# A fused attention, expert and reaction layer: the order of the start, LoRA's rounding in three pieces, and the loads

## The chip, the core and the metric

The kernel runs on one core of a Trainium2 chip. The metric is the device time of one execution in microseconds, the median of several. The engines of the core work side by side and meet at semaphores: TensorE (PE) multiplies, VectorE (DVE), ScalarE (ACT) and GpSimd (POOL) work on elements, SyncE (SP) issues transfers, and ScalarE can issue some too. Every engine runs its own instructions in the order in which they are written.

## The reference

There are 8 items of 512 tokens with 256 features, and four layers that each add to x:

```python
# 0: scores, masked softmax over the tokens (3 kinds of mask), pooled and divided by the count
attn_in = jnp.tanh(jnp.einsum('bsd,da->bsa', hidden, W1) + b1)
scores = jnp.einsum('bsa,a->bs', attn_in, v)
p = jax.nn.softmax(masked_scores, axis=-1)
pooled = jnp.einsum('bjl,bld->bjd', p, hidden) / cnt[..., None]
# 1: a 256x256 matrix chosen by category
x = x + einsum('bti,bio->bto', x, selected_W) + selected_b
# 2: an MLP 256 -> 1024 -> 256 with relu; wi and wo carry a common and an expert LoRA of rank 16 (8 experts)
# 3: a reaction-diffusion term with neighbours along tokens and along features
du_dt = zX * lap_x + zY * lap_y + zR * y * (1.0 - y)
```

## The kernel before

**Arithmetic.** Every large product is made of three passes of TensorE: each operand is split into a rounded part (`_hi`, by ScalarE) and a remainder (`_lo`, by VectorE or GpSimd), and `split_matmul` (L332) multiplies hi by hi (L334), lo by hi (L335) and hi by lo (L336).

**Item by item.** The loop runs over the 8 items b; `step(b)` on each engine does the MLP of item b and, in between, the attention and layer 1 of item n = b + 1. `hidden(b, k)` and `output(b, k)`, k from 0 to 7, are the MLP's two halves: PE writes a bank `rb`, ScalarE takes its relu (`relu_hidden`, L738), VectorE makes the remainder (`split_hidden`, L1046), and `output` sums into `ob`. Steps 0 and 1 and the last two are written out; the others are a loop. All of the order is fixed by hand, in five streams that wait on each other's semaphores.

**LoRA.** For each item the common and the expert rows are in `la_raw` and `lb_raw`, `la` with 256 + 1024 columns, `lb` with 1024 + 256. `round_lora(n, g)` (ScalarE, L725) and `split_lora(n, g)` (VectorE, L1012) make `la` and `lb` of them in two groups: group 0 is what the fold into wi needs, group 1 (1024 columns of `la`, 256 of `lb`) what the fold into wo needs. `fold` (PE, L472) multiplies them: L486 for wi, L491 for wo; folds 0, 1, 4, 5 are of wi and 2, 3, 6, 7 of wo. `add_w` (L1035) adds a fold to the weights as `w_sum`, ScalarE (L745) and GpSimd (L1227) split the sum.

**Attention.** `project` (L338) and `tanh` make scores of two items at once, `score` (L349) turns them to columns. For items 0 and 1 the running maxima are made by VectorE in the start: `scan_before`, `scan_behind`, `join_maxima` (L942 to L969) write `rowmax`. PE spreads them (`logits`, L421; `spread_blocks`, L374; `spread_rows`, L379), ScalarE takes exponentials (`exps`, L667; `spread_e`, L689; `spread_coef`, L682), and `pool_block` sums. `finish_x1` (L997) divides by the sum times `cnt` and writes `x1n`; `turn` (L457) transposes it, `layer1` multiplies it with the category's matrix.

**The start.** PE runs idle products on zeros (`keep_warm`, L543) where it would stand still: 18 at first, 3, then 12. `counts_by_block` (L912, four instructions L916) makes `cnt` and stands behind the coefficients. GpSimd's `split_h(0)` (L1240) follows ScalarE's `h_hi`. The tables cb and cf and the scalars z are issued on ScalarE's queue, the rest on SP's; `load_xT(b)` from b = 4 waits for `proj_mm`, since it writes where an earlier one was.

Of the kernel before, what the change touches and what calls it, by code (L numbers as in the profile page):

```python
# [30 lines left out]
F = 1024  # L31
# [39 lines left out]
def build(nc, xT_d, xn_d, cf_d, cb_d, masks_d, nbr_d, typeq_d, types_d, ids_d, z_d, w1_d, b1v_d, wc_d, bc_d, wi_d, wo_d,  # L71
          la_common_d, la_expert_d, lb_common_d, lb_expert_d, out_d):
    with ExitStack() as ctx:
# [120 lines left out]
        LORA = [(slice(0, D), slice(0, F)), (slice(D, D + F), slice(F, F + D))]  # L194
# [34 lines left out]
        def _(sp):  # L229
# [34 lines left out]
            load_xT(1)  # L264
            load_xn(0, 0)
# [39 lines left out]
            def step(b, l3=True, left=True):  # L305
# [25 lines left out]
        def _(pe):  # L331
# [217 lines left out]
            keep_warm(18)  # L549
# [5 lines left out]
            keep_warm(12)  # L555
# [8 lines left out]
            fold(0, FOLDS[0])  # L564
            pool_block(0, 2)
            pool_block(0, 3)
            fold(0, FOLDS[1])
            for j in range(J):
                turn(0, j)
            project(2)  # L570
            layer1(0)
            fold(0, FOLDS[2])
            fold(0, FOLDS[3])
            score(2)
            project(3)

            def step(b, slot):
                n = b + 1
                hidden(b, 0)
                first = isinstance(b, int) and b == 0  # L580
                hidden(b, 1)
# [71 lines left out]
        def _(act):  # L653
# [71 lines left out]
            def round_lora(n, g):  # L725
# [3 lines left out]
                need(act, s["fold_mm"], NFOLD * n - 2 + 2 * g)  # L729
                for i, cols in enumerate(LORA[g]):  # L730
                    part, raw = ((la, la_raw), (lb, lb_raw))[i]
# [34 lines left out]
            act.dma_start(cb[:, :], cb_d).then_inc(s["ld_cb"], 16)  # L766
            act.dma_start(cf[:, :], cf_d).then_inc(s["ld_cf"], 16)
            act.dma_start(z[:, :, :], z_d).then_inc(s["ld_z"], 16)
# [15 lines left out]
            round_lora(0, 1)  # L784
            split_w(0, 0)
            split_x1(0)
            split_w(0, 1)
            tanh(2)
            bias_x2(0)
            split_w(0, 2)  # L790
            split_w(0, 3)
# [4 lines left out]
            def step(b, last=False, h_left=True):  # L796
                n = b + 1
                first = isinstance(b, int) and b == 0
                relu_hidden(b, 0)
                if not first and not last:  # L800
                    round_lora(n, 0)
                relu_hidden(b, 1)
                if first:
# [626 lines left out]
```

## Time and profile before

| what | us |
|---|---|
| median of 3 runs | 291.69 (291.45 to 292.18) |
| the profiled execution | 293.73 |
| its span, first to last instruction | 291.9 |
| PE busy | 279.8 (96%) |
| VectorE busy | 228.1 (78%) |
| GpSimd busy | 190.3 (65%) |
| ScalarE busy | 171.3 (59%) |
| mean granted clock of TensorE | 0.986 |

The busy times are of the profiled execution. A matmul's end is modelled, and matmuls overlap, so PE's share is not a share of its peak: a steady matmul of 512 columns starts 0.23 us behind the one before it. Times in rows are microseconds from the first instruction.

### The profile page before, as it was taken

How to read it: one execution, taken by the hardware profiler on the slowest of the kernel's cores; microseconds unless marked ns; L12 is line 12 of the kernel's file. 1: busy time of each engine (PE TensorE's matmuls, PEld its weight loads, DVE VectorE, ACT ScalarE, POOL GpSimd, SP SyncE). 2: the span in 40 equal slices, each digit the busy share in tenths (PEclk: the TensorE clock that was granted, in tenths of full speed). 3: DMA queues.
4: the chain of work that ended last, by engine and by line, in shares of the span. 5: the costliest groups of instructions: out<-in, count | busy, mean ns of one | idle time of the engine just before them, and what ended most of it. 6: DMA issues, size and time to landing. Idle time of an engine off the chain costs nothing.

```text
span 291.9 us, 4999 instructions
## 1 busy us (share of the span) xinstructions
PE 279.8 (96%) x1365; PEld 214.6 (74%) x1365; DVE 228.1 (78%) x357; ACT 171.3 (59%) x300; POOL 190.3 (65%) x159
## 2 busy tenths in 40 slices
PE   7979999999999999999999999999999999999995
PEld 2435567888767877788778878787888878888762
DVE  1757957989969797879798787979797979875565
ACT  2227487755595577665775569366855776455212
POOL 1313365666889945994599639983799459935802
PEclk9978999999999999999999999999999999999999
DMA  7999560060213222151206131603232230012012
GB/s 222 225 297 394 171 145 1 6 157 0 74 36 93 71 94 89 31 133 73 81 29 162 38 108 36 152 10 108 72 89 72 82 98 0 0 75 72 0 72 74
DMA packets 15687, 27.32 MB, mean 94 GB/s; under 512 B 4676, under 2 KB 9284, under 8 KB 15414
## 3 DMA queue, kind: packets, MB, share of 16 engines
q1 hardware_dynamic: 14804, 26.82, 31.8%
q10 hardware_dynamic: 866, 0.29, 0.4%
q8 instruction: 9, 0.15, 0.2%
q14 instruction: 8, 0.07, 0.1%
HBM read 19.23 MB, written 4.19 MB: 80 GB/s over the span
## 4 chain that ended last, share of the span: by engine, by line
PE 78%; DVE 8%; issue 5%; ACT 4%; DMA 3%; ACTq 1%; DVEq 0%
PE rb L334 9%; PE rb L336 9%; PE rb L335 9%; PE ob L334 8%; PE ob L335 8%; PE ob L336 8%; PE xb L334 4%; PE xb L335 4%; PE xb L336 4%; PE tb L491 3%; DMA cb<-cb_dram 3%; PE tb L457 2%; PE tb L486 2%; DVE lb L1017 2%; PE xb L406 1%
## 5 line engine op out<-in xcount | busy, mean ns | idle before, releaser
L1046 DVE SCALAR_TENSOR_TENSOR hid_lo<-rb,hid_hi 128x512 fp32r<-128x512 f32 x64 | 43.9, 685 | 31.3 <-ACT hid_hi L738 30.9
L738 ACT ACTIVATE hid_hi<-rb 128x512 fp32r<-128x512 f32 x64 | 38.0, 594 | 45.2 <-PE rb L336 44.7
L1227 POOL TENSOR_TENSOR wo_lo<-w_sum,wo_hi 128x512 fp32r<-128x512 f32 x32 | 41.0, 1303 | 30.9 <-ACT wo_hi L745 30.9
L1227 POOL TENSOR_TENSOR wi_lo<-w_sum,wi_hi 128x512 fp32r<-128x512 f32 x32 | 42.1, 1338 | 28.6 <-ACT wi_hi L745 28.5
L334 PE MATMUL ob<-hid_hi,wo_hi 128*128 128x512 f32 x128 | 52.0, 406 | 0.4
L334 PE MATMUL rb<-x_hi,wi_hi 128*128 128x512 f32 x128 | 50.9, 398 | 0.0
L335 PE MATMUL ob<-hid_lo,wo_hi 128*128 128x512 f32 x128 | 50.2, 392 | 0.0
L336 PE MATMUL ob<-hid_hi,wo_lo 128*128 128x512 f32 x128 | 50.0, 391 | 0.0
L336 PE MATMUL rb<-x_hi,wi_lo 128*128 128x512 f32 x128 | 49.9, 390 | 0.0
L335 PE MATMUL rb<-x_lo,wi_hi 128*128 128x512 f32 x128 | 49.9, 390 | 0.0
L334 PEld LDWEIGHTS ob<-hid_hi,wo_hi 128*128 128x128 f32 x128 | 24.1, 188 | 6.6 <-issue 2.0
L334 PEld LDWEIGHTS rb<-x_hi,wi_hi 128*128 128x128 f32 x128 | 24.1, 188 | 6.3 <-DVE w_sum L1040 0.8
L336 PEld LDWEIGHTS ob<-hid_hi,wo_lo 128*128 128x128 f32 x128 | 24.0, 188 | 5.3
L336 PEld LDWEIGHTS rb<-x_hi,wi_lo 128*128 128x128 f32 x128 | 24.0, 188 | 5.2
L745 ACT ACTIVATE wo_hi<-w_sum 128x512 fp32r<-128x512 f32 x32 | 19.1, 629 | 14.8 <-DVE w_sum L1040 14.8
L335 PEld LDWEIGHTS rb<-x_lo,wi_hi 128*128 128x128 f32 x128 | 24.1, 188 | 4.7
L335 PEld LDWEIGHTS ob<-hid_lo,wo_hi 128*128 128x128 f32 x128 | 24.1, 189 | 4.0
L1017 DVE SCALAR_TENSOR_TENSOR la<-la_raw,cf,la 128x256 fp32r<-128x256 f32 (+1 forms) x16 | 23.6, 1472 | 2.6 <-ACT la L732 2.5
L1243 POOL TENSOR_TENSOR h_lo<-xn,h_hi 128x1024 fp32r<-128x1024 f32 x8 | 19.5, 2443 | 4.8 <-ACT h_hi L657 4.8
L1040 DVE SCALAR_TENSOR_TENSOR w_sum<-tb,wi 128x512 f32<-128x512 f32 x30 | 19.8, 681 | 1.7 <-PE tb L486 1.6
L1040 DVE SCALAR_TENSOR_TENSOR w_sum<-tb,wo 128x512 f32<-128x512 f32 x32 | 20.5, 681 | 0.0
L745 ACT ACTIVATE wi_hi<-w_sum 128x512 fp32r<-128x512 f32 x32 | 18.8, 627 | 2.5 <-DVE w_sum L1040 2.5
(169 smaller groups left out, 563.5 us busy)
## 6 DMA issues: line engine op xcount, KB each, us to landing
scratch<-xT_dram SPq DMA_DIRECT2D x8, 512.0 KB, 9.4
xn<-xn_dram SPq DMA_DIRECT2D x8, 512.0 KB, 5.4
out_dram<-scratch SPq DMA_DIRECT2D x7, 512.0 KB, 2.6
x_next<-x SPq DMA_DIRECT2D x14, 224.0 KB, 2.5
la_raw<-la_expert_dram SPq DMA_DIRECT2D x8, 320.0 KB, 4.0
lb_raw<-lb_expert_dram SPq DMA_DIRECT2D x8, 320.0 KB, 4.8
wc_raw<-wc_dram SPq DMA_DIRECT2D x8, 256.0 KB, 2.6
wi<-wi_dram SPq DMA_DIRECT2D x1, 1024.0 KB, 13.4
```

The costliest lines, as they stand in the source:

```text
L334: pe.matmul(out, w_hi, x_hi, start=first, stop=False)
L335: pe.matmul(out, w_hi, x_lo, start=False, stop=False)
L336: return pe.matmul(out, w_lo, x_hi, start=False, stop=last)
L457: mm = pe.transpose(tb_[:, c, j * P:(j + 1) * P], x1n[:, j, c * P:(c + 1) * P], cf[:, CF_ID:CF_ID + P])
L491: mm = pe.matmul(to[:, k * D:(k + 1) * D], la[:, D + kf * P:D + (kf + 1) * P], lb[:, F:F + D], start=True, stop=True)
L738: act.activation(hid_hi[:, k % 2, :], rb[k % 2][:, :], ACT.Relu).then_inc(s["hid_hi_done"], 1)
L745: act.activation(wfold(FOLDS[i], "hi"), w_sum[:, i % WS, :], ACT.Copy).then_inc(s["w_hi_done"], 1)
L1017: v.scalar_tensor_tensor(out=part[:, cols], in0=raw[:, cols], scalar=cf[:, CF_LO + i:CF_LO + i + 1], in1=part[:, cols].bitcast(F32), op0=A ...
L1040: v.scalar_tensor_tensor(out=w_sum[:, i % WS, :], in0=fold_bank(n, i)[:, :], scalar=LORA_ALPHA, in1=wfold(FOLDS[i], "raw"), op0=ALU.mult, ...
L1046: v.scalar_tensor_tensor(out=hid_lo[:, k % 2, :], in0=rb[k % 2][:, :], scalar=0.0, in1=hid_hi[:, k % 2, :].bitcast(F32), op0=ALU.max, op1= ...
L1227: pool.tensor_tensor(wfold(FOLDS[i], "lo"), w_sum[:, i % WS, :], wfold(FOLDS[i], "hi").bitcast(F32), ALU.subtract).then_inc(s["w_lo_done"], 1)
L1243: pool.tensor_tensor(h_lo[:, :, 0:D], xn[:, ds(n & 1, 1), :, 0:D].rearrange("p o j d -> p (o j) d"), h_hi[:, :, 0:D].bitcast(F32), ALU.sub ...
```

## The change

1. In the start, `counts_by_block` goes ahead of the scans. cb and cf are issued on SP behind xT(1), z behind the first LoRA load. `split_h(0)` on GpSimd waits for `rowmax`. `keep_warm` has 16 at first, and the 12 become 3, then 5 behind the first scan, then 6 behind the second.
2. VectorE makes x1 directly behind the coefficients; LoRA's parts, the folds and `add_w` follow. On PE the turns, project(2) and then the folds of wi stand ahead of layer 1, project(3) behind it; the folds of wo and score(2) come behind hidden(0, 0). `reaction` goes to the end of step 0.
3. All xT are issued ahead of wo; in the loop `load_xn` is issued ahead of `load_lora`, and in the start the expert's LoRA rows come behind xT(3).
4. LoRA has three pieces: group 1 is `lb`'s 256 columns and the first 512 of `la`, and a new group 2 has the last 512 of `la`. Folds 2 and 3 wait for group 1, fold 6 for group 2. Group 2 stands on ScalarE behind the fifth relu, on VectorE behind the two `add_w` that read folds 2 and 3.
5. In step 1, `spread_in`, `spread_coef` and `spread_e` go ahead of the work on folds 6 and 7.

```diff
-        LORA = [(slice(0, D), slice(0, F)), (slice(D, D + F), slice(F, F + D))]
+        LORA = [[("la", slice(0, D)), ("lb", slice(0, F))],
+                [("lb", slice(F, F + D)), ("la", slice(D, D + F // 2))],
+                [("la", slice(D + F // 2, D + F))]]
+        NLORA = 5
...
             load_xT(1)
+            sp.dma_start(cb[:, :], cb_d).then_inc(s["ld_cb"], 16)
+            sp.dma_start(cf[:, :], cf_d).then_inc(s["ld_cf"], 16)
             load_xn(0, 0)
...
-            load_lora(0)
             load_xT(2)
             load_xT(3)
+            load_lora(0)
+            sp.dma_start(z[:, :, :], z_d).then_inc(s["ld_z"], 16)
             load_wc(0, 0)
             sp.dma_start(wi[:, :, :], wi_d).then_inc(s["ld_wi"], 16)
+            for b in range(XR, B):
+                load_xT(b)
             sp.dma_start(wo[:, :, :], wo_d).then_inc(s["ld_wo"], 16)
-            load_xT(4)
-            load_xT(5)
-            load_xT(6)
             load_xn(1, 1)
-            load_xT(7)
...
                 if i in (0, 2):
-                    pe.wait_ge(s["lora_done"], 4 * n + i + 2)
+                    pe.wait_ge(s["lora_done"], lora_count(n, i // 2) + 2)
+                elif i == 6:
+                    pe.wait_ge(s["lora_done"], lora_count(n, 2) + 1)
...
-            keep_warm(18)
+            keep_warm(16)
...
-            keep_warm(12)
+            keep_warm(3)
+            pe.wait_ge(s["srow_step"], 1)
+            keep_warm(5)
+            pe.wait_ge(s["srow_step"], 2)
+            keep_warm(6)
             logits(0)
...
             relu_hidden(b, 0)
+                if first:
+                    split_w(b, 2)
+                    split_w(b, 3)
...
                 if first:
+                    round_lora(n, 0)
                     split_w(b, 4)
                     split_w(b, 5)
-                    round_lora(n, 0)
...
+                if isinstance(b, int) and b == 1:
+                    spread_coef(1)
+                    spread_e(n)
                 split_w(b, 6)
                 split_w(b, 7)
...
             blocked_rows()
+            counts_by_block()
...
+                if second:
+                    spread_in(1)
                 add_w(b, 6)
                 add_w(b, 7)
...
                 add_w(n, 3)
+                split_lora(n, 2)
...
                 finish_x3(b)
+                if first:
+                    reaction()
...
+            pool.wait_ge(s["rowmax_done"], 1)
             split_h(0)
```

On VectorE in the start, from the end of the coefficients, before (`cnt` is the counts, `la` and `lb` are LoRA's, `x1n` is x1, `w_sum` a folded weight, L1024 the remainder of x1):

```order
L984 SCALAR_TENSOR_TENSOR coef<-coef_raw,cf,coef 128x512
L916 SCALAR_TENSOR_TENSOR cnt<-cnt_a,cf,cnt_b 128x8 x4
L1017 SCALAR_TENSOR_TENSOR la<-la_raw,cf,la 128x256
L1017 SCALAR_TENSOR_TENSOR lb<-lb_raw,cf,lb 128x1024
L1001 TENSOR_TENSOR den<-xb,cnt 128x2
L1004 RECIPROCAL den<-den 128x2
L1008 SCALAR_TENSOR_TENSOR x1n<-xb,den,xn 128x256 x2
L874 COPY scol<-rb 128x12x2
L1040 SCALAR_TENSOR_TENSOR w_sum<-rb,wi 128x512
L1001 TENSOR_TENSOR den<-xb,cnt 128x2
```

and now:

```order
L999 SCALAR_TENSOR_TENSOR coef<-coef_raw,cf,coef 128x512
L1016 TENSOR_TENSOR den<-xb,cnt 128x2
L1019 RECIPROCAL den<-den 128x2
L1023 SCALAR_TENSOR_TENSOR x1n<-xb,den,xn 128x256 x2
L889 COPY scol<-rb 128x12x2
L1034 SCALAR_TENSOR_TENSOR la<-la_raw,cf,la 128x256
L1016 TENSOR_TENSOR den<-xb,cnt 128x2
L1019 RECIPROCAL den<-den 128x2
L1023 SCALAR_TENSOR_TENSOR x1n<-xb,den,xn 128x256 x2
L1034 SCALAR_TENSOR_TENSOR lb<-lb_raw,cf,lb 128x1024
```

The four counts are gone from here, LoRA's first group stands behind the first and behind the second pair of x1n, and both w_sum come later still.

On VectorE in step 1, between the fourth and the sixth split of the MLP (`hid_lo`), before:

```order
L1046 SCALAR_TENSOR_TENSOR hid_lo<-rb,hid_hi 128x512
L1017 SCALAR_TENSOR_TENSOR la<-la_raw,cf,la 128x1024
L1017 SCALAR_TENSOR_TENSOR lb<-lb_raw,cf,lb 128x256
L1046 SCALAR_TENSOR_TENSOR hid_lo<-rb,hid_hi 128x512
L1001 TENSOR_TENSOR den<-xb,cnt 128x2
L1004 RECIPROCAL den<-den 128x2
L1008 SCALAR_TENSOR_TENSOR x1n<-xb,den,xn 128x256 x2
L1040 SCALAR_TENSOR_TENSOR w_sum<-tb,wo 128x512 x2
L1046 SCALAR_TENSOR_TENSOR hid_lo<-rb,hid_hi 128x512
```

and now:

```order
L1063 SCALAR_TENSOR_TENSOR hid_lo<-rb,hid_hi 128x512
L1034 SCALAR_TENSOR_TENSOR lb<-lb_raw,cf,lb 128x256
L1034 SCALAR_TENSOR_TENSOR la<-la_raw,cf,la 128x512
L1063 SCALAR_TENSOR_TENSOR hid_lo<-rb,hid_hi 128x512
L1016 TENSOR_TENSOR den<-xb,cnt 128x2
L1019 RECIPROCAL den<-den 128x2
L1023 SCALAR_TENSOR_TENSOR x1n<-xb,den,xn 128x256 x2
L1057 SCALAR_TENSOR_TENSOR w_sum<-tb,wo 128x512 x2
L1034 SCALAR_TENSOR_TENSOR la<-la_raw,cf,la 128x512
L1063 SCALAR_TENSOR_TENSOR hid_lo<-rb,hid_hi 128x512
```

`lb` and half of `la` stand where all of `la` stood; the other half of `la` stands between the two w_sum and the sixth split. The same holds in every step.

## Rows read from the trace of the kernel before

**Rows 1.** The span in 40 slices: PE's busy tenths, its granted clock.

```profile
PE   7979999999999999999999999999999999999995
PEclk9978999999999999999999999999999999999999
```

**Rows 2.** Waits of PE: us in total, times, longest us.

```profile
PE tb L491 <- DVE lb L1017: 2.2, 6, 0.7
```

**Rows 3.** The chain that ended last, in the start: start us, us, what.

```profile
2.63 7.64 DMA cb<-cb_dram
...
25.67 0.48 DVE la L1017
```

**Rows 4.** Timeline of the scans: start, us, engine, line, tiles [idle before].

```profile
10.37 0.37 DVE L887 TENSOR_SCALAR blocked<-cb,own 128x4 f32<-128x4 bf16 x1 [0.60 <-DMA cb<-cb_dram]
...
12.28 1.22 DVE L948 TENSOR_TENSOR_SCAN x<-tb,caps 96x512 f32<-96x512 f32 x1
...
14.65 1.50 DVE L967 TENSOR_TENSOR x<-x 96x512 f32<-96x512 f32 x1
...
13.25 2.35 POOL L1243 TENSOR_TENSOR h_lo<-xn,h_hi 128x1024 fp32r<-128x1024 f32 x1 [1.84 <-ACT h_hi L657]
```

**Rows 5.** Timeline from the maxima to layer 1, PE and VectorE.

```profile
16.98 1.33 PE L421 MATMUL xb<-rowmax,sel_f 128*128 128x512 f32 x2 [1.86 <-DVE rowmax L968]
...
19.67 2.05 PE L379 MATMUL tb<-rowmax,sel_f 128*128 128x512 f32 x2
...
22.68 2.87 PE L345 MATMUL rb<-scratch,w 128*64 128x512 f32 x8
...
24.60 1.03 DVE L916 SCALAR_TENSOR_TENSOR cnt<-cnt_a,cf,cnt_b 128x8 f32<-128x8 f32 x4
...
26.07 1.28 DVE L1017 SCALAR_TENSOR_TENSOR lb<-lb_raw,cf,lb 128x1024 fp32r<-128x1024 f32 x1
...
28.20 0.39 PE L334 MATMUL xb<-h_hi,p_hi 128*128 128x258 f32 x1 [0.29 <-DVE x1n L1008]
...
31.17 1.94 PE L345 MATMUL ob<-scratch,w 128*64 128x512 f32 x8
...
33.45 0.47 PE L334 MATMUL xb<-x_hi,wc_hi 128*128 128x512 f32 x1 [0.35 <-issue]
```

**Rows 6.** A window: us, busy of five engines, granted clock, DMA share, GB/s.

```profile
17.78:24.60 6.82, 6.82 (x24) 2.85 (x24) 2.33 (x6) 4.44 (x11) 0.87 (x2) 0.50 1.01 397
```

**Rows 7.** Timeline of VectorE in step 0, the later maxima.

```profile
66.23 0.67 DVE L967 TENSOR_TENSOR scratch<-scratch 96x512 f32<-96x512 f32 x1
```

**Rows 8.** Timeline of steps 0 and 1: two outputs, a split.

```profile
52.43 0.47 PE L334 MATMUL ob<-hid_hi,wo_hi 128*128 128x512 f32 x1
...
74.97 0.69 DVE L1046 SCALAR_TENSOR_TENSOR hid_lo<-rb,hid_hi 128x512 fp32r<-128x512 f32 x1 [0.41 <-ACT hid_hi L738]
...
79.43 0.47 PE L334 MATMUL ob<-hid_hi,wo_hi 128*128 128x512 f32 x1
```

**Rows 9.** Timeline of steps 1 and 4 around LoRA's second group.

```profile
90.52 0.74 PE L491 MATMUL tb<-lb,la 128*128 128x256 f32 x4 [0.69 <-DVE lb L1017]
...
180.68 2.45 DVE L1017 SCALAR_TENSOR_TENSOR la<-la_raw,cf,la 128x1024 fp32r<-128x1024 f32 x1 [0.24 <-ACT la L732]
183.06 0.68 DVE L1017 SCALAR_TENSOR_TENSOR lb<-lb_raw,cf,lb 128x256 fp32r<-128x256 f32 x1
...
183.87 0.74 PE L491 MATMUL tb<-lb,la 128*128 128x256 f32 x4 [0.34 <-DVE lb L1017]
...
186.51 2.56 POOL L1227 TENSOR_TENSOR wi_lo<-w_sum,wi_hi 128x512 fp32r<-128x512 f32 x2
...
189.51 1.04 PE L457 MATMUL tb<-cf,x1n 128*128 128x128 f32 x8
```

**Rows 10.** Timeline of step 1: w_sum of folds 6 and 7, carry.

```profile
79.21 1.27 DVE L1040 SCALAR_TENSOR_TENSOR w_sum<-tb,wo 128x512 f32<-128x512 f32 x2
...
82.18 0.64 PE L406 MATMUL xb<-xn,e 128*32 128x258 f32 x8 [0.68 <-ACT e L689]
```

More of the change, by code:

```diff
@@ L570, in _ @@
             project(2)
+            fold(0, FOLDS[0])
+            fold(0, FOLDS[1])
             layer1(0)
-            fold(0, FOLDS[2])
-            fold(0, FOLDS[3])
-            score(2)
             project(3)
@@ L580, in step @@
                 first = isinstance(b, int) and b == 0
+                if first:
+                    fold(b, FOLDS[2])
+                    fold(b, FOLDS[3])
+                    score(2)
                 hidden(b, 1)
@@ L728, in round_lora @@
                     act.wait_ge(s["ld_lora"], 2 * 16 * (n + 1))
-                need(act, s["fold_mm"], NFOLD * n - 2 + 2 * g)
-                for i, cols in enumerate(LORA[g]):
-                    part, raw = ((la, la_raw), (lb, lb_raw))[i]
+                need(act, s["fold_mm"], NFOLD * n - (0 if g else 2))
+                for name, cols in LORA[g]:
+                    part, raw, i = (la, la_raw, 0) if name == "la" else (lb, lb_raw, 1)
                     act.activation(part[:, cols], raw[:, cols], ACT.Copy,
@@ L784, in _ @@
             round_lora(0, 1)
+            round_lora(0, 2)
+            split_x1(0)
+            tanh(2)
             split_w(0, 0)
-            split_x1(0)
             split_w(0, 1)
-            tanh(2)
             bias_x2(0)
-            split_w(0, 2)
-            split_w(0, 3)
             tanh(3)
@@ L830, in step @@
                 relu_hidden(b, 4)
+                round_lora(n, 2)
                 split_w(n, 0)
@@ L1010, in finish_x1, with split_lora @@
                                            op1=ALU.add).then_inc(s["x1_done"], 1)
-            def split_lora(n, g):
-                for i, cols in enumerate(LORA[g]):
-                    part, raw = ((la, la_raw), (lb, lb_raw))[i]
-                    v.wait_ge(s["lora_hi_done"], 4 * n + 2 * g + i + 1)
+            def split_lora(n, g, places=(0, 1)):
+                for at, (name, cols) in enumerate(LORA[g]):
+                    if at not in places:
+                        continue
+                    part, raw, i = (la, la_raw, 0) if name == "la" else (lb, lb_raw, 1)
+                    v.wait_ge(s["lora_hi_done"], lora_count(n, g) + at + 1)
                     v.scalar_tensor_tensor(out=part[:, cols], in0=raw[:, cols], scalar=cf[:, CF_LO + i:CF_LO + i + 1],
@@ L1137, in step @@
                 second = isinstance(b, int) and b == 1
+                split_hidden(b, 0)
                 if first:
+                    v.wait_ge(s["ld_wo"], 16)
+                    add_w(b, 2)
+                    add_w(b, 3)
+                    scores_in(2)
                     fill_rows(m3)
-                split_hidden(b, 0)
                 if not first and not last:
@@ L1162, in step @@
                     scan_before(1)
-                if second:
-                    spread_in(1)
                 split_hidden(b, 2)
@@ L1201, in step @@
                 finish_x3(b)
+                if first:
+                    reaction()
             step(0)
@@ L1286, in _ @@
             split_wc(0)
-            for i in range(4):
+            for i in range(2):
                 split_w(0, i)
             split_h(1)
+            for i in range(2, 4):
+                split_w(0, i)
             selectors()
```

31 lines of the change are left out of this document (11 added, 20 removed).

## The prediction, made before the run

> **What bounds the kernel now.** I read the page first: PE is busy in nearly every slice, and the slices that are not full are the first four, two of which also show a granted clock of 0.7 and 0.8 [rows 1]. So the kernel is a TensorE stream of fixed work behind a start of about 33 us in which PE waits. The waits of PE, by total, name what is left beyond the start: `tb` (the fold of LoRA into wo) waits for VectorE's L1017 six times, 2.2 us in total, the longest 0.7 us [rows 2]; the one other wait of the loop with an engine's name is L406's for ScalarE's `e`, 0.68 us in step 1 [rows 10]. The order of the loop and the start are therefore two separate sums.
>
> In the start, the chain of waits runs through the landing of `cb`, VectorE's scans and maxima, PE at the low clock, the coefficients, and then four `cnt` instructions and two of LoRA on VectorE before x1 [rows 3, 5]. The windows show the granted clock: 0.50 (1.2 GHz) from 17.78 to 24.60 [rows 6], 1.00 on both sides of it. Just before it fell PE had stood idle for 1.86 us, until the row maxima at 16.98 [rows 5].
>
> **The start, part by part.** All times are of the profiled execution.
>
> Loads and counts. Now cb and cf are issued on SP behind both xT(0) and xT(1), ahead of xn(0), and no longer on ACT. cb is 133 KB behind the 1 MB of xT, which at this start's rates is in before 8, so I take 9.0, and cf soon after. cb landed at 2.63 + 7.64 = 10.27 before [rows 3]. VectorE finishes its counts at 9.8, just before L887 (10.37, after a wait of 0.60) [rows 4]. `blocked` then starts 0.6 earlier, but the four `cnt` instructions (1.07 with their links, from 24.60 to 25.67 [rows 5]) now stand ahead of the scans. The scan starts at 9.8 + (12.28 - 10.37) + 1.07 = 12.8, where it was 12.28: 0.5 later. Bounds: with cb in at 8 the same, since counts() bounds it; with cb no earlier than before and cf only with xn(0), about 12, another 0.55 later.
>
> h_lo. POOL's split_h(0), 2.35 us from 13.25, now waits for the row maxima. L967 beside it took 1.50; L967 in the later group, which started when POOL was idle, took 0.67 [rows 4, 7]. Gain 0.83; the bound on the other side is 0. From the scan to PE's first matmul on the maxima it was 16.98 - 12.28 = 4.70 [rows 4, 5], now 3.87: at 16.6, 0.4 earlier. The moved instruction then ends at 18.9 and its reader, the first pool_block, starts after 22: hidden. The Trainium skill (SBUF — State Buffer, "SBUF: two separate sides") says that VectorE with two SBUF inputs and GpSimd take a shared port pair in turn, each for a whole instruction; the two lengths of L967 fit that.
>
> The clock. keep_warm is split 3, 5, 6, the 5 released by the first scan and the 6 by the second, so that PE idles 0.7 us near 13.5 and hardly at all until 16.6. I expect no low level at 17.78. What that is worth, from rows at either level: L379 took 2.05 and should take about 1.0; the six small L374 and L375 some 0.4 less; the projection 2.87 against 1.94 [rows 5]. On the path to the coefficients are L379 and the small ones, 1.4 us, of which ScalarE's exponentials hide a little; coef should be ready at 22.7; it was ready at 24.6, when VectorE turned to `cnt`, so 1.9 in all. The projection ends at 22.5, so it does not hold pool_block back. If the clock falls all the same, the projection ends at 24.5 and pool_block starts then, 1.0 earlier than before (22.68 + 2.87 = 25.55).
>
> x1 directly behind the coefficients. `cnt` 1.07, `la` 0.48 and `lb` 1.28 leave the path between coef and x1 [rows 3, 5]. Two of pool_block's blocks take 1.1 us: VectorE starts x1 at 24.0 where it started at 27.3, behind `lb`, and x1n 0 and 1 are done at 25.2. Late next is score(1): ScalarE rounds LoRA (1.6 us) before tanh(1), so score(1) runs 24.4 to 25.4, and blocks 2 and 3 start at 25.4 where they started at 28.20. The x1n of blocks 2 and 3 end at 27.8, the turns at 28.1, project(2), with xT(5) landed, at 30.0. The `lb` part now stands between x1n and split_x1, 27.8 to 29.1, while ScalarE waits for the turns until 28.1 and writes x_hi until 29.2, so it costs nothing there. x_lo is done at 30.5, the two folds beside it. layer1 starts at 30.5, 2.95 before 33.45 [rows 5].
>
> To the first hidden. layer1 2.75, project(3) 1.9: PE is at hidden(0,0) at 35.2. add_w, ScalarE's and POOL's two halves of wi (1.3 each) now start only after x_lo: w_sum 31.2 and 31.9, wi_lo 33.2 and 34.5. x2_lo of the second half is ready at 35.2. So three chains end within 0.7 us of each other; I count 0 for them. The two folds of wo and score(2) moved behind hidden(0,0) without a change in length; they cover the third LoRA piece. The shift of 2.95 us stands.
>
> The load order. wo is now issued behind xT(6) and xT(7), which wait for project(1), so near 23.6 us instead of 11.44; behind 2 MB at 400 GB/s (the rate of the window [rows 6]) it lands near 32, and its reader add_w(0,2) comes at 39. The wait on SP stands ahead of xn(1) and the masks too; their readers come at 36.6 and later. LoRA's expert rows land behind xT(2) and xT(3), at about 21, needed at 21.9: 0.9 us of cover, the smallest of the start.
>
> Step 0. The LoRA rows of item 1 still land near 42.5, since their issue waits for the last split at 37.2; round_lora(1,0) is now ahead of two split_w. ScalarE reaches the third relu near 48.7 and VectorE its split near 49.4, where PE needs it 2.95 us earlier than 52.43: 49.5 [rows 8]. Cost 0; up to 0.5 the other way.
>
> **The loop.** In a steady step PE stands 0.34 us before L491, plus 0.1 of issue, because VectorE does la (2.45) and then lb (0.68) first [rows 9]. Now lb comes first and only half of la: 180.4 + 0.7 + 1.2 = 182.3, before PE arrives at 183.37. The wait goes: 0.4 in each of four steps; at 90.52 the wait is 0.69, so 0.75; in step 6 it is shorter, so 0.25 [rows 9, 2]. The other half of la comes behind add_w 2 and 3: 0.7 to 1.3 us on VectorE. There VectorE is 1.2 us earlier than it was, so finish_x1(n,1) is no later. In step 1 spread_in moves ahead of two w_sum (1.27 us), so `e` comes 1.2 earlier and the wait of 0.68 at L406 goes, another 0.75 with its share of issue; but reaction() at the end of step 0 adds 0.8 to VectorE, of which 0.41 falls into its idle time before 74.97, and the hidden split before output(1,1), for which PE's instruction at 79.43 already stands 0.3 late, moves by 0.4 [rows 8, 10]. xn ahead of LoRA on SP: xn needs nothing late; LoRA is issued some 3 us later and lands 7 us before use. Loop: 1.6 + 0.75 + 0.25 + 0.75 - 0.4 = 2.95.
>
> **Sum.** 2.95 + 2.95 = 5.9 on an execution of 293.73 (span 291.9 and 1.8 around it): 287.8. The median of the runs, 291.69, is 2.0 less than the profiled execution; some of that may be a clock that fell later or less there, and then that part of the gain isn't theirs. With the whole gain it is 285.8, without the clock's 1.3 it is 287.1. I take 286.3.
>
> **Rivals.**
> 1. The clock falls as before, or a little later, beside the pool blocks. For it: the idle stretch near 13.5 remains and many of the kept-warm instructions are only moved. Against: the stretch just before the fall is filled. Start 1.7 instead of 2.95: 287.1 to 287.6.
> 2. The loop's gain is eaten: the wait moves from L491 to the turns (L457), because the third LoRA piece stands before finish_x1(n,1), or to hid_lo. For it: VectorE is without idle time from 61 to 74 us. Start alone: 288.7.
> 3. Slower: the same third piece, at its worst. If it runs beside POOL's wi_lo (2.56 for two from 186.51 [rows 9]) it takes 1.3 and not 0.7, and if the first half does not end earlier because it too is stretched, x1n comes 1.3 later and the turn at 189.51, which has 0.5 to spare, waits 0.8 to 1.3 in each of seven steps: up to 9 us. It decides from 6 us on, that is 0.85 a step; at 1.3 a step 295. The rule of the Trainium skill above (same page and section) speaks for it, since both instructions read two SBUF inputs.
> 4. The move of cb and cf to the queue with 1 MB ahead delays them. DMA: Bandwidth & Descriptors, "Queues, rings and completion order" in the Trainium skill says that an engine takes queue rows in turn, which would serve small loads on a row of their own sooner. This trace rather shows the small row waiting: 7.6 us for 133 KB [rows 3]. At the bound, 0.55 on the forecast; in the range.
>
> **Chances.** Forecast 0.50 (285.2 to 287), rival 1 0.25, rival 2 0.14, rival 3 0.06, the rest, between rival 2 and no change, 0.05. A difference under 0.3% (0.9 us) can't be told from none. Faster 0.90, same 0.04, slower 0.06. Range 285.0 to 289.0.
>
> **What would show it.** Right: no granted clock under 1.00 before the end (or the step of the clock was wrong); L967 in the start at 0.7; scan at 12.8, layer1 near 30.5 and the first hidden near 35.2; L491's successor without a wait for VectorE in steps 1 to 6; L406 near 78 us without a wait for `e`. Wrong: a wait at the turns or at ob for hid_lo, a wait of ScalarE for `la_raw` in the start, PE waiting at score(1) for over 1 us, or step 0 losing what the start gave.

## The result, and the profile after

The changed kernel is slower. In its own comparison its 12 timed runs have a median of 296.71 us against 292.14 for the kernel before, ratio 1.0164, 95% interval [1.0136, 1.0192]. A second comparison on another chip (`a_again`, below) gave 296.20 against 292.71, ratio 1.0128 [1.0075, 1.0182]. The medians are of all runs, while the ratios leave out the slow ones (those more than 1.5% above the fastest of their kernel), so a kernel with a wide scatter looks better by its ratio. The forecast was 286.3, range 285.0 to 289.0, with a chance of 0.06 for slower: it missed the sign.

| | before | after |
|---|---|---|
| median of the runs, same chip | 292.14 us | 296.71 us |
| profiled execution, its span, mean granted clock | 293.73, 291.9, 0.986 | 297.25, 295.4, 0.988 |
| first matmul on the row maxima | 16.98 us | 17.44 us |
| first pool block | 25.48 | 23.62 |
| layer 1 of step 0 | 33.45 | 34.56 |
| carry sums for item 1 ("carry 1", the first `xb<-xn,e` behind hidden(0,1)) | 43.80 | 45.40 |
| carry 2, carry 3 | 82.18, 109.16 | 84.26, 112.02 |
| first matmul of the tail (`tb<-x,nbr_end`) | 284.62 | 288.13 |

Of both kernels the table's times are starts of PE rows in one profiled execution. From carry 1 on, both programs have nearly the same matmuls to do, so the stretch from carry 1 to the tail is the loop's price: 240.82 us before, 242.73 after. The rest of the loss is in the start. (The tail is the work behind the last item; a pool block is one call of `pool_block`.)

The start after the change, on VectorE and PE (start us, us, engine, line, tiles [idle before <- releaser]):

```profile
9.11 0.17 DVE L918 CAST types<-types_i 128x8 f32<-128x8 int32 x1 [3.69 <-DMA types_i<-types_dram]
...
12.22 1.04 DVE L931 SCALAR_TENSOR_TENSOR cnt<-cnt_a,cf,cnt_b 128x8 f32<-128x8 f32 x4
...
13.54 1.22 DVE L963 TENSOR_TENSOR_SCAN x<-tb,caps 96x512 f32<-96x512 f32 x1
...
15.91 0.69 DVE L982 TENSOR_TENSOR x<-x 96x512 f32<-96x512 f32 x1
```

```profile
14.82 2.58 PE L556 MATMUL ob<-zeros 128*128 128x512 bf16 x11 [1.39 <-DVE x L963]
...
23.62 0.36 PE L342 MATMUL xb<-h_hi,p_hi 128*128 128x258 f32 x1 [0.21 <-DVE coef L999]
...
25.80 1.36 PE L361 MATMUL rb<-b1v,tanhT 128*128 128x2 f32 x8 [0.99 <-ACT tanhT L775]
...
31.10 2.96 PE L353 MATMUL ob<-scratch,w 128*64 128x512 f32 x8
```

L982 is L967 of before: 0.69 us instead of 1.50 [rows 4], as priced. The scan starts at 13.54, not at 12.28 [rows 4]: `cnt` stands ahead of it, and the types landed 0.95 later in this execution. From coefficients to pool block the shift holds (25.48 to 23.62). Then PE waits for a tanh, and the reason stands on ScalarE, and in the chain that ended last:

```profile
23.62 0.51 ACT L747 ACTIVATE la<-la_raw,cf 128x256 fp32r<-128x256 f32 x1 [0.93 <-DMA lb_raw<-lb_expert_dram]
```

```profile
9.21 14.33 DMA lb_raw<-lb_expert_dram
23.62 0.51 ACT la L747
```

The expert rows of LoRA landed at 23.5 us, where ScalarE wanted them 0.93 earlier. The last row of PE above shows the other thing: project(2) took 2.96 us and not 1.94 [rows 5]. The windows of the changed kernel (us, busy of PE, PEld, DVE, ACT, POOL, granted clock, DMA share, GB/s) say why:

```profile
17.80:24.60 6.80, 6.00 (x35) 2.83 (x33) 2.68 (x7) 4.55 (x11) 2.30 (x2) 1.00 1.02 326
24.60:31.40 6.80, 5.69 (x28) 4.65 (x29) 4.11 (x11) 3.48 (x7) 1.92 (x3) 0.63 1.02 395
31.40:38.20 6.80, 6.80 (x26) 3.37 (x24) 3.79 (x7) 4.10 (x8) 2.16 (x2) 0.87 0.37 101
```

The low level (1.2 GHz) did not go. It stood at 17.8 to 24.6 before [rows 6] and stands at 26.4 to 33.2 now, in both kernels for 6.8 us, but now beside score(1), the turns, project(2) and the folds, which are all on the path.

In the loop the wait of [rows 2] is gone from every steady step, and others have come. The list of PE's waits (us in total, times, longest us):

```profile
PE ob L342 <- DVE hid_lo L1063: 1.1, 1, 1.1
PE rb L361 <- ACT tanhT L775: 1.0, 1, 1.0
...
PE tb L501 <- DVE la L1034: 0.6, 1, 0.6
```

### The profile page after: what moved, and what is told of

It reads as the page before. It is cut to its first block, busy times and chain, and to the rows that moved or that the text cites. A ratio compares the mean times of both kernels' runs of the same rounds, so it can differ in the third digit from the quotient of the medians.

```text
span 295.4 us, 5055 instructions
## 1 busy us (share of the span) xinstructions
PE 282.8 (96%) x1365; PEld 214.8 (73%) x1365; DVE 235.6 (80%) x365; ACT 172.3 (58%) x308; POOL 190.2 (64%) x159
## 4 chain that ended last, share of the span: by engine, by line
PE 82%; DMA 5%; DVE 4%; issue 3%; SPq 3%; ACT 2%; DVEq 0%; ACTq 0%
PE ob L342 9%; PE rb L342 9%; PE rb L344 9%; PE rb L343 9%; PE ob L343 9%; PE ob L344 9%; DMA lb_raw<-lb_expert_dram 5%; PE xb L342 4%; PE xb L344 4%; PE xb L343 4%; PE tb L465 3%; PE tb L501 3%; PE tb L496 2%; PE ob L353 2%; PE xb L453 1%
## 5 line engine op out<-in xcount | busy, mean ns | idle before, releaser
L1249 POOL TENSOR_TENSOR wi_lo<-w_sum,wi_hi 128x512 fp32r<-128x512 f32 x32 | 44.3, 1407 | 35.3 <-ACT wi_hi L760 35.2
L1249 POOL TENSOR_TENSOR wo_lo<-w_sum,wo_hi 128x512 fp32r<-128x512 f32 x32 | 47.8, 1514 | 27.5 <-ACT wo_hi L760 27.5
L1265 POOL TENSOR_TENSOR h_lo<-xn,h_hi 128x1024 fp32r<-128x1024 f32 x8 | 19.5, 2441 | 12.4 <-DVE rowmax L983 7.7
L1034 DVE SCALAR_TENSOR_TENSOR lb<-lb_raw,cf,lb 128x1024 fp32r<-128x1024 f32 (+1 forms) x16 | 24.2, 1510 | 1.0 <-ACT lb L747 0.9
L1034 DVE SCALAR_TENSOR_TENSOR la<-la_raw,cf,la 128x512 fp32r<-128x512 f32 (+1 forms) x24 | 23.0, 962 | 0.0
```

Source lines behind the costliest of these rows:

```text
L1034: v.scalar_tensor_tensor(out=part[:, cols], in0=raw[:, cols], scalar=cf[:, CF_LO + i:CF_LO + i + 1], in1=part[:, cols].bitcast(F32), op0=A ...
L1249: pool.tensor_tensor(wfold(FOLDS[i], "lo"), w_sum[:, i % WS, :], wfold(FOLDS[i], "hi").bitcast(F32), ALU.subtract).then_inc(s["w_lo_done"], 1)
L1265: pool.tensor_tensor(h_lo[:, :, 0:D], xn[:, ds(n & 1, 1), :, 0:D].rearrange("p o j d -> p (o j) d"), h_hi[:, :, 0:D].bitcast(F32), ALU.sub ...
```

## The experiments

All were timed in 5 rounds beside runs of the kernel before on the same chip. Three stretches of the profiled executions (carry 1 to 2, 2 to 3, 3 to tail) repeat within about 0.1 us wherever the code in them was the same, whatever the start had done, with one exception: from carry 3 to the tail `b_again` took 0.36 more than the same program did the first time. A difference of 0.1 to 0.4 us in that stretch is therefore not safe by one execution.

| us on PE | maxima to carry 1 | carry 1 to 2 | carry 2 to 3 | carry 3 to tail | carry 1 to tail | mean clock |
|---|---|---|---|---|---|---|
| before | 26.82 | 38.38 | 26.98 | 175.46 | 240.82 | 0.986 |
| b_again | 26.00 | 38.38 | 26.97 | 175.82 | 241.17 | 0.994 |
| after | 27.96 | 38.86 | 27.76 | 176.11 | 242.73 | 0.988 |
| a_again | 25.33 | 38.86 | 27.79 | 176.16 | 242.81 | 0.999 |
| u_reaction | 29.38 | 37.49 | 27.78 | 176.11 | 241.38 | 0.988 |
| u_lora2 | 30.14 | 38.94 | 27.67 | 175.47 | 242.08 | 0.992 |
| u_loads | 27.74 | 38.87 | 27.80 | 176.11 | 242.78 | 0.994 |
| u_loraload | 25.07 | 38.88 | 27.80 | 176.12 | 242.80 | 1.000 |
| u_react_lload | 25.62 | 37.48 | 27.74 | 176.22 | 241.44 | 0.998 |
| best3 | 25.61 | 37.56 | 27.69 | 175.51 | 240.76 | 0.999 |
| u_tanh | 25.57 | 37.54 | 27.69 | 175.51 | 240.74 | 1.000 |
| p_reaction | 25.86 | 39.76 | 26.98 | 175.53 | 242.27 | 0.994 |
| p_pieces | 25.16 | 37.36 | 29.06 | 186.63 | 253.05 | 0.998 |
| p_pieces_xn | 26.22 | 38.29 | 27.11 | 176.14 | 241.54 | 0.994 |
| p_step1 | 26.28 | 37.67 | 27.71 | 175.53 | 240.91 | 0.994 |
| p_loraload | 28.73 | 38.38 | 26.99 | 175.54 | 240.91 | 0.986 |

**The two kernels again.** `b_again` and `a_again` are the two kernels unedited.

> The kernel before, unchanged, once more, for the granted clock of each of its runs. Theory A (the clock): the low level falls into the first third of the start in most of its runs (mean clock about 0.986), and in fewer runs of the changed kernel (0.993 in nine of twelve), so the changed kernel lost more elsewhere than the profile's 3.5 us: ratio 1.000, clocks near 0.986. Rival: the clock falls in few runs of either (0.993), and then the split of the warming instructions changed nothing in the medians: ratio 1.000, clocks near 0.993.

> The changed kernel unchanged, on the same chip as three edits of the kernel before, so that its ratio does not rest on another chip. If the loss belongs to the program: ratio 1.012 to 1.019, a layer 1 of step 0 at about 34.6 us, a wait of ScalarE for lb_expert of 0.7 to 1.2 us in the start. If a part of the loss belonged to the chip or to that set of executions: ratio 1.004 to 1.010, with the low clock of 6.8 us shorter or gone.

`b_again`: 292.30 against 292.19, ratio 0.9995 [0.9963, 1.0028], low clock for 3.4 us at 26.2. Its twelve runs have mean clocks from 0.987 to 1.0, five of them between 0.992 and 0.994: the clock moves between executions of one program. Of the seven profiled executions with the old start, only the first has the low level at 17.78 [rows 6]. PE stood idle ahead of the maxima for as long in `b_again`, and for longer in `p_loraload` (below), which has the old start too:

```profile
16.91 1.12 PE L421 MATMUL xb<-rowmax,sel_f 128*128 128x512 f32 x2 [1.89 <-DVE rowmax L968]
```

```profile
17.36 1.12 PE L421 MATMUL xb<-rowmax,sel_f 128*128 128x512 f32 x2 [2.18 <-DVE rowmax L968]
```

The granted clock stayed at 1.00 from 17 to 24 us in both, and in the four other profiled executions with the old start. `a_again`: 1.0128 [1.0075, 1.0182]. Its profiled execution had no low clock before the tail, and layer 1 came at 31.82 and not at 34.56; the wait for the expert rows was there all the same:

```profile
23.34 0.51 ACT L747 ACTIVATE la<-la_raw,cf 128x256 fp32r<-128x256 f32 x1 [0.78 <-DMA lb_raw<-lb_expert_dram]
```

Of those 2.7 us 0.28 stood already at the tanh of block 1, ahead of the low stretch; some 2.5 are the clock, and that may or may not fall into an execution. It does not explain the medians, because the loss is there at equal mean clock: of the timed runs with a mean clock of 0.991 to 0.996, the 69 of the kernel before have a median of 292.47 us, the 9 of the changed one in its first comparison 295.96 and the 3 of `a_again` 296.88; at 0.997 and over, 25 runs of before 291.76, two of `a_again` 295.04. That is 3.3 us or more at equal clock, though the runs are of several chips and some groups are small.

**reaction() back in the start** (`u_reaction`), and alone moved on the kernel before (`p_reaction`, the reverse edit):

```diff
             split_lora(0, 0, (1,))
+            reaction()
             split_x1(0)
...
                 finish_x3(b)
-                if first:
-                    reaction()
```

> The changed kernel with reaction() back in the start (ahead of split_x1, beside ScalarE's x_hi) instead of behind step 0. Theory (port): the four small instructions took 2.0 us on VectorE there because two of them have two SBUF inputs and waited for GpSimd's part_maxima, and the output behind them waited 1.1 us for hid_lo: the ratio falls from 1.016 to about 1.012 (1.2 us), and the wait of PE at 78.7 us is gone. Rival (that stretch is late for another reason, since VectorE had no idle time there before): under 0.3 us, with the wait still there.

> The kernel before with one edit: reaction() behind step 0 instead of in the start. Theory (port): two of its four small instructions have two SBUF inputs and wait for GpSimd's part_maxima, about 1.2 us together; it takes 1.9 us in all, of which 0.4 fall into VectorE's idle time, and the carry of item 2 comes 1.0 to 1.5 us later against the carry of item 1; ratio 1.003 to 1.005. The prediction's figure: 0.4 us (0.8 of work, 0.4 hidden), ratio 1.001. Rival: 0, if the loss in the changed kernel came from step 0's other edits.

`u_reaction` 0.9994 [0.9952, 1.0037], with runs from 291.0 to 298.9 and a median of 293.81 against 292.19, so its ratio says little; `p_reaction` 1.0041 [1.0007, 1.0075]. The stretch from carry 1 to 2 shows the effect by itself: 1.37 less in the one, 1.38 more in the other. VectorE and POOL of the changed kernel at the border of steps 0 and 1, and what PE waits for behind them:

```profile
75.74 1.17 POOL L1288 TENSOR_TENSOR rest<-rest,mid 96x516 f32<-96x516 f32 x1
75.88 1.05 DVE L945 TENSOR_TENSOR zc<-z 128x8 f32<-128x8 f32 x1
76.97 0.17 DVE L946 TENSOR_SCALAR zc<-zc 128x8 f32<-128x8 f32 x1
...
77.17 0.46 DVE L947 TENSOR_TENSOR zc<-zc,z 128x8 f32<-128x8 f32 x1
...
78.71 0.47 PE L342 MATMUL ob<-hid_hi,wo_hi 128*128 128x512 f32 x1 [1.10 <-DVE hid_lo L1063]
```

An addition of two tensors of 8 elements a partition took 1.05 us beside POOL's L1288 and ended with it (76.93 and 76.91); the operation of the same size with one tensor took 0.17. In the start, where nothing stood against it, the same addition takes 0.16:

```profile
28.30 0.16 DVE L940 TENSOR_TENSOR zc<-z 128x8 f32<-128x8 f32 x1
28.49 0.17 DVE L941 TENSOR_SCALAR zc<-zc 128x8 f32<-128x8 f32 x1
```

(These two rows are of `u_tanh`; POOL stood idle then.) reaction() is 1.96 us at its new place and not 0.8. The Trainium skill (SBUF — State Buffer, "SBUF: two separate sides") says that VectorE with two SBUF inputs and GpSimd hold their shared ports for a whole instruction; by that an 8-element operation waits as long as a large one, and these rows agree.

**LoRA in two pieces again** (`u_lora2`), and in three on the kernel before (`p_pieces`, `p_pieces_xn`):

```diff
-                [("lb", slice(F, F + D)), ("la", slice(D, D + F // 2))],
-                [("la", slice(D + F // 2, D + F))]]
+                [("la", slice(D, D + F)), ("lb", slice(F, F + D))]]
```

> The changed kernel with LoRA in two pieces again (la's 1024 columns, then lb's 256, before the fold into wo), all else as changed. Theory (port): each piece on VectorE reads two SBUF operands and waits out a GpSimd instruction, so a third piece costs VectorE 1.1 us a step, and PE 0.3 at the turns and 0.2 at layer 1, more than the 0.4 it gave back at the fold: the steady step goes from 31.18 to about 31.07 us and 0.7 to 1.2 us are gained over the whole. Rival (the pieces were worth it, and the loss is all in the start and step 1): the step is 0.1 to 0.4 us longer and the ratio rises to 1.018.

> Before, with LoRA in three pieces and nothing else. Theory (the third piece takes VectorE's and ScalarE's time ahead of the turns, beside GpSimd's splits): the 0.34 us wait of TensorE for la at the folds goes, a wait of 0.2 to 0.3 us at the turns and one at layer 1 take its place; a steady step 31.10 to 31.25 us against 31.08, ratio 1.000 to 1.003. Rival (the prediction's own term, 0.4 us a step gained): a steady step 30.7, ratio 0.992 to 0.994.

> Before, with LoRA in three pieces, and in the loop the load of xn ahead of the load of the LoRA rows. Theory (the third piece costs VectorE's and ScalarE's time beside GpSimd's work, and gives the wait at the folds back at the turns and at layer 1): steady step 31.10 to 31.25 us against 31.08 to 31.15, no wait of ScalarE for xn left, ratio 1.000 to 1.004. Rival one (the prediction's term of 0.4 us a step): 30.7 us, ratio 0.992 to 0.994. Rival two (the 2 us a step of the run before came from the pieces and not from the load's place): steady step over 32 us, ratio above 1.03.

`u_lora2` 1.0068 [1.0031, 1.0105], median 296.59 against 292.19, with its start disturbed (maxima to carry 1 30.14); its stretch from carry 3 on is 0.6 us shorter than the changed kernel's. `p_pieces` gave 1.0536 [1.0482, 1.059], 15.7 us, which no theory had. ScalarE's waits in it point at the cause:

```profile
ACT h_hi L666 <- DMA xn<-xn_dram: 21.1, 7, 3.8
```

SP issues the LoRA rows of the item after next behind a wait for the last piece, and that piece now comes later; in this kernel the load of xn stood behind that wait. `p_pieces_xn` swaps the two, as the changed kernel has them (in the loop, load_xn ahead of load_lora): the wait is gone, ratio 1.0014 [0.9982, 1.0047], carry 3 to tail 176.14 against 175.46 and 175.82, a steady step (mean of the four between carry 3 and carry 7) 31.19 against 31.08 and 31.16. So the pieces cost 0.3 to 0.7 us there. Rival two is out, and so is the prediction's 30.7. In the changed kernel the steady step reads so on VectorE:

```profile
183.50 1.87 DVE L1034 SCALAR_TENSOR_TENSOR lb<-lb_raw,cf,lb 128x256 fp32r<-128x256 f32 x1
...
185.29 0.95 DVE L1034 SCALAR_TENSOR_TENSOR la<-la_raw,cf,la 128x512 fp32r<-128x512 f32 x1
...
189.44 1.45 DVE L1034 SCALAR_TENSOR_TENSOR la<-la_raw,cf,la 128x512 fp32r<-128x512 f32 x1
```

and PE behind them:

```profile
192.05 1.31 PE L465 MATMUL tb<-cf,x1n 128*128 128x128 f32 x8
...
196.25 0.47 PE L342 MATMUL xb<-x_hi,wc_hi 128*128 128x512 f32 x1 [0.15 <-issue]
```

LoRA's second half is 1.87 + 0.95 + 1.45 = 4.27 us of VectorE where it was 2.45 + 0.68 = 3.13 [rows 9]. GpSimd's row beside the first of them, and the one beside the last:

```profile
183.20 1.89 POOL L1260 TENSOR_TENSOR scratch<-x 128x1020 f32<-128x1020 f32 x1
...
189.04 2.99 POOL L1249 TENSOR_TENSOR wi_lo<-w_sum,wi_hi 128x512 fp32r<-128x512 f32 x2
```

`lb` ends at 185.37, 0.28 behind the end of L1260. The wait at the folds, 0.34, is gone, and it comes back as 0.27 in the turns (1.31 against 1.04 [rows 9]) and 0.15 at layer 1, which did not wait before.

**The spreads of step 1** (`p_step1`, the kernel before with this part alone):

```diff
+                if second:
+                    spread_in(1)
                 add_w(b, 6)
                 add_w(b, 7)
...
-                if second:
-                    spread_in(1)
                 split_hidden(b, 2)
```

(and spread_coef and spread_e ahead of split_w 6 and 7 on ScalarE.)

> Before, with only the spreads of coefficients of step 1 moved ahead of the work on folds 6 and 7. Prediction's own term: 0.75 us gained for good, ratio 0.9974. Theory: the 0.68 us wait of TensorE at L406 goes and carry 1 to carry 2 takes 37.5 to 38.0 us against 38.38, but VectorE's LoRA work behind it is that much later, so that carry 2 to carry 3 takes 27.5 to 27.8 against 26.98, and the sum from carry 1 to carry 3 is within 0.3 us of 65.36; ratio 0.999 to 1.001.

0.9996 [0.9968, 1.0023]. Carry 1 to 2 is 0.71 shorter and carry 2 to 3 0.73 longer, and the row shows where it went; this wait was 0.69 before [rows 9]:

```profile
79.70 0.64 PE L406 MATMUL xb<-xn,e 128*32 128x258 f32 x8
...
88.75 0.74 PE L491 MATMUL tb<-lb,la 128*128 128x256 f32 x4 [1.14 <-DVE lb L1017]
```

PE runs 0.7 earlier into a queue on VectorE that is no shorter, and meets it 9 us behind the wait that was removed. In the changed kernel the same wait, at 92.77, is the 0.6 of L501 in the list above.

**The loads of the start.** `u_loads` puts every start load back to its old place, `u_loraload` only the expert rows; `p_loraload` moves the expert rows alone on the kernel before, the other way.

```diff
+            load_lora(0)
             load_xT(2)
             load_xT(3)
-            load_lora(0)
```

> The changed kernel with every load of the start in its old place and on its old queue (cb, cf, z on ScalarE's; the expert's LoRA rows ahead of xT(2); wo ahead of xT(4)); the loop's order of xn and LoRA stays changed. Theory (landing): the types landed 1 us later and the expert's rows at 23.7 instead of 18.9, so that the scans, ScalarE's tanh(1) and with them score(1) and x1 were late; with the old order the first hidden comes 1.5 to 3 us earlier than 39.7 and the ratio falls to 1.008 or so. Rival (the clock's fall to 1.2 GHz between 26 and 33 us made the loss): the first hidden comes under 0.7 us earlier, and in runs with a mean clock of 0.993 the time does not change.

> The changed kernel with one load moved back: the expert's LoRA rows of item 0 are issued ahead of xT(2) and xT(3) again; everything else as changed, cb and cf on SP too. Theory (landing): those rows landed 23.7 to 25.6 us into the span, ScalarE stood 0.9, 2.7 and 3.5 us for them in three profiles of the changed order, and tanh(1), score(1), x1 and the low clock that followed PE's idle time came from that. Now they land near 19, ScalarE does not wait, layer 1 starts near 31.5 and the first hidden near 36.5 us; the median falls 3 us, to a ratio near 1.006. Rival (the start is late for VectorE's scans and the order of the folds): layer 1 stays behind 33.5, ratio above 1.011.

> Before, with the load of the expert rows of step 0 moved behind xT(2) and xT(3), as in the changed kernel. They should land at 22 to 24 us against 18.9. Theory (a late landing costs only where the work that reads the rows was moved ahead of it): in the kernel before ScalarE reads them at 23.8 to 24.2 us, so the wait is 0 to 0.4 us and the ratio 0.999 to 1.002. Rival (the later landing, or the traffic that it moves, costs by itself): layer 1 of step 0 0.9 us or more later than 33.45, ratio 1.003 to 1.005.

`u_loads` 1.0076 [1.0036, 1.0115]: ScalarE waits no longer, but xT(4) stands behind wo again, and project(2), which is earlier than it was before the change, waits for it:

```profile
29.37 3.42 PE L352 MATMUL ob<-scratch,w 128*64 128x512 f32 x8 [1.60 <-DMA scratch<-xT_dram]
```

`u_loraload` 1.0024 [0.9995, 1.0054]. So four DMA issues (two of expert rows past two of x) are 1.0 to 1.4% of the changed kernel, 3 to 4 us, in comparisons on different chips, and its runs lie close together (292.5 to 294.8) where the changed kernel's spread over 4 us. The theory had named the place, and expected 1.006; it is worth more. At a mean clock of 0.997 and over (11 of its 12 runs) its median is 293.65, 1.9 above the 291.76 of before and 1.4 above before's 292.24 in the same comparison, which is about the loop's 1.8. (`best3`, below, has 292.79 there with a loop that costs nothing, so such a match is good to a microsecond.) `p_loraload` 1.0037 [0.9998, 1.0076], median 294.70 against 292.71: the theory (0 to 0.4 us of wait, since the kernel before reads the rows later) fell, the rival stands. The rows came at 25.0 there, and layer 1 at 35.73:

```profile
25.07 0.51 ACT L732 ACTIVATE la<-la_raw,cf 128x256 fp32r<-128x256 f32 x1 [2.45 <-DMA lb_raw<-lb_expert_dram]
```

```profile
27.24 1.87 PE L353 MATMUL rb<-b1v,tanhT 128*128 128x2 f32 x8 [2.50 <-ACT tanhT L760]
```

**The parts together.** `u_react_lload` is `u_loraload` with reaction() back; `best3` also has two pieces of LoRA, so it keeps the new order of the start, xT ahead of wo, and the spreads of step 1. `u_tanh` is `best3` with

```diff
-            round_lora(0, 0)
             tanh(1)
+            round_lora(0, 0)
```

> As the one before, and reaction() back in the start. Theory: the two losses add up, since one sits in the start and the other at the border of steps 0 and 1 where VectorE is the bound; 1.3 us less than the one before, ratio near 1.002, the kernel before's time within a microsecond. Rival: an earlier start is given back in steps 0 and 1 (VectorE without idle time there), so the ratio stays at 1.005 or more and the distance from the first hidden to the carry of item 2 grows.

> As the one before, and LoRA in two pieces again: what stays of the change is the order of the start, the warming instructions, h_lo behind the maxima, and step 1's spreads. Theory (port): the steady step goes back from 31.17 to 31.05 us and 0.9 us are gained, so that this is faster than the kernel before by 1 us or more, ratio 0.995 to 0.998. Rival: the three pieces are worth their gain, and this is slower than the one before.

> best3 with ScalarE's tanh of block 1 ahead of its LoRA rounding in the start. Theory (the tanh stands 1.5 us behind its input, and score(1), pool blocks 2 and 3 and the second turn wait in a row behind it): tanh at about 23 us, score(1) at 24.0 to 24.6 us instead of 25.5, layer 1 of step 0 0.7 to 1.1 us earlier than best3's 30.7 at the same clock, ratio to before 0.995 to 0.998. Rival (the chain is late by VectorE's x1 and splits, which need the LoRA rounding or the coefficients anyway): score(1) earlier, layer 1 of step 0 within 0.2 us of 30.7, ratio 0.998 to 1.001.

1.0009 [0.9973, 1.0045], 0.9993 [0.9957, 1.0029] and 1.0009 [0.9977, 1.0042]. All three are level with the kernel before; none beats it, though 0.995 to 0.998 was expected of `best3` and, by the theory, of `u_tanh`. Of `u_tanh` the rival was right: score(1) came at 23.52, but layer 1 at 30.49 against 30.69, and measured from the maxima (16.30 and 16.49) that is 14.19 against 14.20. The next pool blocks and the second turn wait for VectorE's x1n:

```profile
24.65 0.39 PE L341 MATMUL xb<-h_hi,p_hi 128*128 128x258 f32 x1 [0.19 <-DVE x1n L1018]
...
26.85 0.83 PE L464 MATMUL tb<-cf,x1n 128*128 128x128 f32 x4 [0.53 <-DVE x1n L1018]
```

## Why the prediction was wrong, by its own steps

The 4.57 us between the medians divide so. The loop costs 1.8 (242.77 against 241.0, means of two executions each). Its parts, each alone on the kernel before, measured against the same 241.0: reaction() +1.3, three pieces +0.5, the spreads of step 1 -0.1, in sum +1.7. The rest, 2.8 us there and 1.7 in `a_again`'s comparison, is in the start and goes with the late expert rows: with them early the ratio is 1.0024, within the loop's share.

How the late rows make that loss is shown only in part. In `a_again`'s profiled execution ScalarE waited 0.78 us for them, and carry 1 came at 42.63 all the same, as in `u_loraload` (42.71) and ahead of before (43.80, `b_again` 42.91). In that execution the wait was not a loss. A loss is seen where the rows landed at 25 or later, or where the low clock fell behind them: carry 1 at 46.74 in `u_reaction`, 46.92 in `u_lora2`, 46.09 in `p_loraload`, 45.40 in the changed kernel. And one result speaks against the late rows as a fixed price: `u_reaction` has them late too, and its six runs at a mean clock of 0.997 and over have a median of 291.69, level with before.

1. **"LoRA's expert rows land behind xT(2) and xT(3), at about 21, needed at 21.9: 0.9 us of cover, the smallest of the start."** This step failed first. They landed at 23.3, 23.5, 25.3 and 25.6 in four executions with the new order (`a_again`, after, `u_reaction`, `u_lora2`), never at 21, and at 25.0 in `p_loraload`. The landing was forecast as a point, and both its error (2.3 us at least) and the spread from one execution to the next (2.3) were larger than the cover. The list at the prediction's end names a wait of ScalarE in the start as a thing that would prove it wrong, and that is what came.
2. **"I expect no low level at 17.78", worth 1.3 or more.** The level did leave 17.78, but six other executions with the old start did not have it there either, with 0.8 to 2.2 us of idle time ahead of the maxima, so the split of the warming instructions can't take the credit. In the changed kernel and in `u_reaction`, `u_lora2` and `u_loads` it stood at 26 to 33 us for 3.4 or 6.8 us; in `a_again` it did not come. Rival 1 had this at 0.25 and priced it at 1.3; beside score(1), turns and project(2) it cost some 2.5 at layer 1. Nor was there so much to win: before's 25 runs at a mean clock of 0.997 and over have a median of 291.76, and all of its medians lie between 292.1 and 292.8, so the clock was worth about 0.7 of the median and not 1.3.
3. **x1 directly behind the coefficients, layer 1 at 30.5.** From the first pool block to layer 1 7.8 us were forecast, and `u_loraload` and `best3` took 7.62 and 8.02 at full clock, so the chain was laid out rightly. But the kernel before took 7.97 there too, at full clock from 24.6 on: its pool block was late for the low clock (2.87 of projection [rows 5]), under which `cnt` and LoRA had lain hidden. The two gains, clock and x1, were one gain, and both were counted in part. The fairest sight of the step is `p_pieces`, the one profiled execution with the old start and no low stretch: 8.61 us from pool block to layer 1 there, 7.62 to 8.33 in the five with the new start and full clock. (Its only edit in the start is the third piece.) But `p_pieces` has the earliest carry 1 of all:

```profile
41.23 0.64 PE L413 MATMUL xb<-xn,e 128*32 128x258 f32 x8
```

It is 25.16 behind the maxima. The four with the new start, early expert rows and full clock have carry 1 at 41.87 to 42.71, 25.07 to 25.62 behind the maxima. So even where the rows came early the new start bought nothing, which is why `best3` is only level with the kernel before.
4. **"I count 0" for three chains within 0.7 us at hidden(0,0).** PE waited 0.41 there (39.73 after), and layer 1 to carry 1 is 10.84 against 10.35: half a microsecond of the start's shift lost. In `best3` and `u_tanh` that stretch is 11.4, a whole one lost.
5. **Scan, maxima, L967.** L967 was right. The scan was forecast at 12.8 and came at 13.54, with 0.95 us of later types in it; where the types came early (`best3`, `u_react_lload`, `u_loads`, `u_tanh`) it started at 12.4 to 12.7.
6. **Folds: "0.4 in each of four steps", and "VectorE is 1.2 us earlier than it was, so finish_x1(n,1) is no later".** The wait went as said; the 1.2 us did not exist, since the `lb` piece in front grew from 0.68 to 1.87 beside POOL's L1260. Rival 2 named the turns as the next wait, rightly, rival 3 the mechanism, rightly, and both mis-sized it: a steady step lost 0.1 or less, where rival 3 had 0.8 to 1.3.
7. **L406: "another 0.75".** The wait went and 0.73 came back 9 us later at the folds of step 1. The step looked at one wait and not at the next one of the same engine on VectorE's full queue, though the prediction itself says that VectorE has no idle time from 61 to 74 us, just ahead of it.
8. **reaction(), a cost of 0.4 in the sum of the loop.** 1.38 measured. The term took 0.8 of work from nowhere near POOL and set 0.41 of idle time against it; at the new place it takes 1.96.

Rival 4 (cb and cf late) did not come: VectorE never waited for them. That wo lands late cost nothing, as said. All the steps that failed erred to the same side, and most of them at places where the prediction had itself written down a margin under 1 us or a full engine.

What stays open: why the expert rows land up to 2.3 us apart in executions of the same order, and what decides whether an execution has 0, 3.4 or 6.8 us of low clock. Executions with early expert rows and the new start kept a mean clock of 0.997 or more in 42 of 48 timed runs (`u_loraload`, `u_react_lload`, `best3`, `u_tanh`), the changed kernel with its late ones in 2 of 18 (after and `a_again`), `p_loraload` in none of 12, before in 25 of 116. But `u_reaction` and `u_lora2`, with late rows too, did in 9 of 25, and why `u_reaction` did so without a loss in its start is open as well. That late rows and low clock tend to go together is measured, how is not.

## What to carry to other kernels

A removed wait is worth only what the next wait on the same engine leaves: follow PE to its next meeting with the full engine before counting it, in this kernel 9 us further on, where all of 0.7 came back. When work is pulled forward in a start, list each DMA that it reads with the landing spread of several executions, not of one: here it was 2.3 us, and a cover of 0.9 was no cover. The same holds for the low clock: a stretch seen in one profile is not a gain in the median. Small VectorE operations are moved by what GpSimd does beside their new place, not by their own length.

## What the runs showed of the hardware

- An 8-element VectorE addition of two SBUF tensors took 1.05 us beside GpSimd and 0.16 without it; the same-sized operation with one took 0.17 in both places. `lb` of 128x256 took 0.68 at one place and 1.87 at another, where a GpSimd instruction covered it nearly to its end.
- DMAs in one queue at a start: the expert rows of `lb`, 320 KB, took 11.2 us from issue to landing in the profiled execution of before and 14.3 in that of after, with 1 MB put ahead of them and their issue 1.5 to 1.6 us later. 1 MB at the 397 GB/s of [rows 6] is 2.6 us; the landing moved by 4.4 to 6.7 (18.9 to between 23.3 and 25.6). The rows of before and of after, in the DMA issues of the start (size, us to landing):

```profile
lb_raw<-lb_expert_dram SPq DMA_DIRECT2D x1, 320.0 KB, 11.2
```

```profile
lb_raw<-lb_expert_dram SPq DMA_DIRECT2D x1, 320.0 KB, 14.3
```

- The low level of the granted clock (0.50) came in stretches of 3.4 or 6.8 us or not at all in executions of one program, and began at 17.8 us or at 25 to 29 us. It is worth most where it falls on PE work that nothing else hides: in the two executions of the changed kernel layer 1 of step 0 differs by 2.7 us, some 2.5 of them through it, and the later stretches by under 0.1. Idle time of PE did not decide it alone: it fell at 17.8 behind 1.86 us of idle time in one execution, and not there behind 1.89 and 2.18 us in two others.
